# A four-stage graph network: edge slots scattered into node tables before the closing stages

**Profile.** How to read it: one execution, slowest core, us unless ns; L and a number is a source line. 1 busy time by engine, 2 the same in 40 slices (tenths; PEclk the granted TensorE clock), 3 DMA queues, 4 the chain that set the end, 5 groups by cost and what they waited for, 6 DMA issues and landing times. The chain is left out here.

```text
span 3656.9 us, 52253 instructions
## 1 busy us (share of the span) xinstructions
PE 2986.3 (82%) x15696; PEld 2089.8 (57%) x15696; DVE 2338.1 (64%) x6465; ACT 2262.2 (62%) x4991; POOL 1783.5 (49%) x1712
## 2 busy tenths in 40 slices
PE   0398768999867888788799999987775899998986
PEld 0276556778655565555576766665564444443664
DVE  2677646466777778787867676678864233333776
ACT  0277567666546676666677777777762444444885
POOL 0278767746654555566368786867165000000333
PEclk9999889899988998888899999999996999999998
DMA  3275496657663221222146565656275223332996
GB/s 103 70 217 156 123 275 191 186 165 211 182 176 93 61 62 59 66 63 66 49 146 202 166 187 166 189 161 178 85 217 169 67 88 107 107 110 84 320 323 228
DMA packets 663908, 536.78 MB, mean 147 GB/s; under 512 B 58143, under 2 KB 548227, under 8 KB 663487
## 3 DMA queue, kind: packets, MB, share of 16 engines
q1 hardware_dynamic: 618834, 455.92, 41.2%
q0 software_dynamic: 44800, 77.54, 8.3%
HBM read 333.83 MB, written 207.37 MB: 148 GB/s over the span
## 5 line engine op out<-in xcount | busy, mean ns | idle before, releaser
L1044 POOL DMA_INDIRECT arena<-mpn_table,idx x400 | 437.4, 1094 | 127.7 <-issue 113.8
L1031 ACT ACTIVATE dense_x<-dense_rows,dense_shift,dense_rstd 128x128 f32<-128x128 f32 x880 | 359.8, 486 | 24.8 <-DVE dense_shift L1024 23.3
L644 PE MATMUL bank<-ident,arena 128*128 128x128 f32 x1700 | 264.3, 294 | 113.1 <-DMA arena<-mpn_table,idx 26.5
L2212 ACT ACTIVATE hidden<-bank,bn 128x512 f32<-128x512 f32 (+1 forms) x246 | 190.8, 776 | 266.7 <-PE bank L669 256.9
L1740 DVE TENSOR_TENSOR arena<-arena 128x512 f32<-128x512 f32 x350 | 276.7, 797 | 83.0 <-ACT arena L1556 44.6
L2227 DVE BATCH_NORM_STATS2 ystat<-bank 128x6 f32<-128x512 f32 (+1 forms) x123 | 85.7, 697 | 366.6 <-PE bank L669 366.6
L644 PEld LDWEIGHTS bank<-ident,arena 128*128 128x128 f32 x1700 | 211.6, 152 | 178.9 <-issue 128.6
L1550 ACT COPY arena<-bank 128x512 f32<-128x512 f32 x375 | 211.3, 582 | 136.1 <-PE bank L644 77.9
L1745 DVE TENSOR_TENSOR_SCAN arena<-arena 128x512 f32<-128x512 f32 x192 | 261.6, 1363 | 30.2 <-ACT arena L1556 22.6
L656 PE MATMUL bank<-bias,ones_bf 128*128 128x512 bf16 (+1 forms) x519 | 205.5, 396 | 68.7 <-ACT dense_cols L1556 19.9
L2243 POOL TENSOR_TENSOR small<-small 128x1 f32<-128x1 f32 x1 | 0.6, 562 | 534.9 <-DVE small L2273 534.9
(11 more groups left out here) (303 smaller groups left out, 8135.2 us busy)
## 6 DMA issues: line engine op xcount, KB each, us to landing
arena<-keep_row SPq DMA_DIRECT2D x225, 256.0 KB, 4.9
mpn_table<-arena SPq DMA_DIRECT2D x150, 256.0 KB, 3.4
arena<-gcn_table SPq DMA_DIRECT2D x125, 256.0 KB, 3.6
gcn_table<-arena SPq DMA_DIRECT2D x100, 256.0 KB, 3.4
arena<-mpn_table SPq DMA_DIRECT2D x100, 256.0 KB, 4.1
dense_rows<-in_x SPq DMA_DIRECT2D x97, 256.0 KB, 3.9
x_nodes<-dense_x SPq DMA_DIRECT2D x97, 256.0 KB, 3.5
z_rows<-x_nodes SPq DMA_DIRECT2D x97, 256.0 KB, 3.0
```

What stands on the lines that cost most here:

```text
L644: ins = nc.tensor.transpose(bank[:, j * P:(j + 1) * P], src[0:P, j, :], ident[0:P, 0:P])
L1031: ins = nc.scalar.activation(to[0:P, j, :], rows_[0:P, j, :], ACTF.Identity, bias=shift[:, j:j + 1], scale=rstd[:, j:j + 1])
L1044: return nc.gpsimd.indirect_dma_start(out=to, out_offset=None, in_=frm, in_offset=bass.IndirectOffsetOnAxis(ap=index, axis=0))
L2212: ins = nc.scalar.activation((h0, h1)[c][u][:, 0:C], psum[b][:, 0:C], ACTF.Relu, bias=bn[:, b_t1 + c:b_t1 + c + 1], scale=bn[:, b_s1 + c:b ...
```

**Timings so far.**

| what | value |
|---|---|
| median time (3 runs) | 3653.63 us (3651.81 to 3660.58) |
| the profiled execution: time, span | 3658.53 us, 3656.9 us |
| busy: TensorE (PE) | 2986.3 us, 82% |
| busy: VectorE (DVE) | 2338.1 us, 64% |
| busy: ScalarE (ACT) | 2262.2 us, 62% |
| busy: GpSimd (POOL) | 1783.5 us, 49% |
| moved by DMA | 536.78 MB, mean 147 GB/s |

**Task.**

```python
# L0: three GCN layers; L1: GAT with 4 heads; L2: four message rounds; L3: GINE
msg = relu(h[src] + edge_attr)
aggr = segment_sum(msg, dst, n)
z = (1.0 + eps) * h + aggr
z = relu(batchnorm(z @ W1, g1, b1))      # mean and variance over all nodes
z = z @ W2
z = relu(batchnorm(z, g2, b2))
x = layernorm(h + (z + h))
```

**Change tried.** Five things. (1) Each dense group also stores (1 + eps) times its rows to a new table `z_nodes` (a GpSimd step `zeta`, a store `zst`). (2) At the start of the MLP, GpSimd scatters the slots' z rows into `z_nodes` and then their x3 rows into `x3_nodes`, so that MLP and last pass run over the 98 node groups alone, and both the scatter over `out` and the correction of the statistics go away. A load of node rows waits for as many slot groups as its nodes need (`need_i`). The rows pass through `kept_rows`. (3) The GAT phase has four groups in flight (`UA` 4) with 13 pieces of the arena each. (4) The ranks of dense groups are spread until the end of the last phase and drawn together within each phase. (5) Which groups' y stays on chip is chosen anew: 55 of the 98 node groups stay, where 25 slot groups and 30 node groups did.

```diff
-        UD, US, UF, UG, UA, UM = 7, 4, 3, 4, 3, 6
+        UD, US, UF, UG, UA, UM = 7, 4, 3, 4, 4, 6
...
-            d, rank = "dense", 2000 + k if k < NG * 2 // 5 else GE + (k - NG * 2 // 5) * (EG + ME + EG // 2) / (NG - NG * 2 // 5)
+            d, rank = "dense", 2000 + k if k < NG * 2 // 5 else GE + (k - NG * 2 // 5) * (EG + ME + EG) / (NG - NG * 2 // 5)
+            if rank < 2000:
+                rank = rank // EG * EG + 0.25 * EG + 0.45 * (rank % EG)
...
+            add((d, "zeta", k), "POOL", 1.3, -5, (d, "norm3", k))
+            add((d, "zst", k), "SP", 0.4, rank, (d, "zeta", k), lag=3.6)
...
+                        if step == "zeta":
+                            pool.wait_ge(S("normed"), turn["dense", "norm3", k])
+                            nc.gpsimd.tensor_scalar(nm(dT1[u])[0:P, 0:J, :], dX[u][0:P, 0:J, 0:D], eps1[0:P, 0:1], None,
+                                                    ALU.mult).then_inc(S("zetas"), 1)
...
-        UT, KEPT_OF, KEPT_AT = 5, 10, (0, 3, 6)
-        slots_first = list(range(NG, NG + EG)) + list(range(NG))
...
+        UT, EARLY = 5, NG - EG
+        early = [g for g in range(EARLY) if g % 5 in (0, 3)]
+        kept = {g: n for n, g in enumerate(early + list(range(EARLY, NG)))}
...
+        for k in range(EG):
+            add(("put", "zin", k), "SP", 0.4, -100, lag=3.6)
+            add(("put", "z", k), "POOL", 5.2, 2 * k, ("put", "zin", k), lag=3.5)
+            add(("put", "x3in", k), "SP", 0.4, 500, ("mlp", "load", NG * 2 // 5 + k), ("put", "z", k), lag=3.6)
+            add(("put", "x3", k), "POOL", 5.2, 100 + k, ("put", "x3in", k), ("put", "z", EG - 1), lag=3.5)
...
+                            if g < 8 or g % 4 == 0:
+                                upto = g if g < 8 else min(g + 3, NG - 1)
+                                need = sp.value_load(need_i[0:1, upto:upto + 1], min_val=1, max_val=EG)
+                                sp.wait_ge(S("slots_put"), need + S.base["slots_put"] if S.base["slots_put"] else need)
...
-                            sp.dma_start(zR[u][0:P, 0:J, :], rows_of(x3_nodes, z_slots, g)).then_inc(S(f"z_in{u}"), 16)
+                            sp.dma_start(zR[u][0:P, 0:J, :], rows_of(z_nodes, g)).then_inc(S(f"z_in{u}"), 16)
...
+                @block.gpsimd
+                def _(pool):
+                    for table, name, passed in ((z_nodes, "z", 16), (x3_nodes, "x3", 32)):
+                        for k in range(EG):
+                            pool.wait_ge(S(f"put_in{k}"), S.at(f"put_in{k}", passed))
+                            tick(pool)
+                            for j in range(4):
+                                nc.gpsimd.indirect_dma_start(
+                                    out=table, in_=put_rows(k)[:, j, :], in_offset=None,
+                                    out_offset=bass.IndirectOffsetOnAxis(ap=dst_s[:, 4 * k + j:4 * k + j + 1], axis=0),
+                                    bounds_check=N - 1, oob_is_err=False).then_inc(S(f"scattered{k % 3}"), 16)
+                            if k:
+                                arrived(pool, name, k - 1)
+                        arrived(pool, name, EG - 1)
...
-            if g < NG:
-                add((l_, "out", i), "SP", 0.4, i, (l_, "lower", i), lag=3.6)
-                add((l_, "done", i), "SP", 0.1, i, (l_, "out", i), *([(l_, "done", at[g - 1])] if g else []))
-            else:
-                add((l_, "scatter", i), "POOL", 5.0, i, (l_, "lower", i), *([(l_, "scatter", at[g - 1])] if g > NG else []))
+            add((l_, "out", i), "SP", 0.4, i, (l_, "lower", i), lag=3.6)
```

More of the change, by code:

```diff
@@ L1 @@
+import math
 import numpy as np
@@ L161, in build @@
         x3_nodes = dram("x3_nodes", [N, D])
-        y_cols = dram("y_cols", [D, N + EP])
+        z_nodes = dram("z_nodes", [N, D])
+        y_cols = dram("y_cols", [D, N])
         ident = sb("ident", [128, 128])
@@ L174, in build @@
         V1 = sb("V1", [D, 2, D])
-        V1n = sb("V1n", [D, 2, D])
         V2 = sb("V2", [D, 2, D])
@@ L370, in _ @@
                     S("cum")
-                    ch.after(nc.vector.tensor_scalar(eps1[:, :], eps1[:, :], 1.0, None, ALU.add))
-                    nc.vector.tensor_scalar(V1n[:, :, :], V1[:, :, :], eps1[:, 0:1], None, ALU.mult).then_inc(S("cum"), 1)
+                    nc.vector.tensor_scalar(eps1[:, :], eps1[:, :], 1.0, None, ALU.add).then_inc(S("cum"), 1)
                     dve.wait_ge(S("cum_p"), S.at("cum_p", 1))
@@ L535, in _ @@
                     sp.dma_start(nT[:, :], as_tiles(sorted_dst, 1)).then_inc(S("tiles_in"), 16)
-                    with nc.allow_non_contiguous_dma(reason="last slot of each group"):
-                        sp.dma_start(top_i[:, :], sorted_dst[0:EP].rearrange("(k w) -> w k", w=GC)[GC - 1:GC, :]).then_inc(S("tiles_in"), 16)
+                    with nc.allow_non_contiguous_dma(reason="first slot of each group"):
+                        sp.dma_start(first_i[:, :], sorted_dst[0:EP].rearrange("(k w) -> w k", w=GC)[0:1, :]).then_inc(S("tiles_in"), 16)
                     sp.dma_start(pT[1:ET, :], sorted_dst[127:EP - 1].rearrange("(t p) -> t p",
@@ L612, in _ @@
                     ch.after(nc.vector.tensor_tensor(idx_own[:, :], cols[:, 5, :], slot_f[:, :], ALU.add))
[L613 to L616, removed]
+                    ch.after(nc.vector.tensor_tensor(begun[:, :, :], first_f[:, :].unsqueeze(1).to_broadcast([1, NG, EG]),
+                                                     edge_f[:, :].unsqueeze(2).to_broadcast([1, NG, EG]), ALU.is_lt))
+                    ch.after(nc.vector.tensor_reduce(need_f[:, :], begun[:, :, :], AX.X, ALU.add))
+                    ch.after(nc.vector.tensor_scalar(need_f[:, :], need_f[:, :], 1.0, None, ALU.max))
+                    ch.after(nc.vector.tensor_copy(need_i[:, :], need_f[:, :]))
                     ch.close()
@@ L708, in build @@
             add((d, "h1", k), "PE", 0.9, rank, (d, "xc", k), fills=1)
-            add((d, "h1r", k), "ACT", 0.7, rank, (d, "h1", k), empties=["h1"])
+            add((d, "h1r", k), "ACT", 0.7, rank, (d, "h1", k), (d, "zst", k - UD), (d, "store", k - UD), empties=["h1"])
             add((d, "h2", k), "PE", 0.9, rank, (d, "h1r", k), fills=1)
@@ L946, in build @@
             ROW = 4 * (D + 1)
-            arena = tmp("arena", [128, US * 5 * ROW + UG * 6 * ROW])
-            assert UA * 14 * ROW <= US * 5 * ROW + UG * 6 * ROW and UM * 6 * ROW <= US * 5 * ROW + UG * 6 * ROW
+            PIECES = US * 5 + UG * 6 + UF * 3
+            arena = tmp("arena", [128, PIECES * ROW])
+            assert UA * 13 <= PIECES and UM * 6 <= PIECES
             def pieces(first, count, per):
@@ L969, in build @@
             gG, gD, gX0, gK, gA, gO = pieces(US * 5, UG, 6)
-            aG, aD, aK, aS0, aS1, aS2, aA, aM, aC0, aC1, aX, aY, aE, aF = pieces(0, UA, 14)
-            aSoft = [arena[:, (14 * u + 3) * ROW:(14 * u + 6) * ROW].rearrange("p (s w) -> p s w", w=ROW)[:, :, 0:GC] for u in range(UA)]
+            aG, aD, aK, aS0, aS1, aS2, aA, aM, aC1, aX, aY, aE, aF = pieces(0, UA, 13)
+            aC0 = aK
+            aSoft = [arena[:, (13 * u + 3) * ROW:(13 * u + 6) * ROW].rearrange("p (s w) -> p s w", w=ROW)[:, :, 0:GC] for u in range(UA)]
             mG, mT, mA, mD, mK, mX = pieces(0, UM, 6)
             aR = [tmp(f"gat_inverse{u}", [128, 4, HEADS]) for u in range(UA)]
-            fX, fY = ([tmp(f"own_{n}{u}", [128, 4, D]) for u in range(UF)] for n in ("rows", "scaled"))
-            fS = [tmp(f"src_rows{u}", [128, 4, D]) for u in range(UF)]
+            fX, fY, fS = ([nm(t) for t in ring] for ring in pieces(US * 5 + UG * 6, UF, 3))
             slots_of = tmp("slots_of", [128, 2 * GC])
@@ L1065, in build @@
                     gain_turn[phase, key[2]] = n + 1
+            zeta_turn = {key[2]: n + 1 for n, key in enumerate([key for key in order["POOL"] if key[1] == "zeta"])}
             res3_turn = {key[2]: n + 1 for n, key in enumerate([key for key in order["DVE"] if key[0] == "src" and key[1] == "res3"])}
@@ L1077, in dense @@
                             sp.dma_start(nm(dG[u])[0:P, 0:J, :], node_rows(a["x"], k)).then_inc(S(f"dense_in{u}"), 16)
+                        elif step == "zst":
+                            sp.wait_ge(S("zetas"), zeta_turn[k])
+                            sp.dma_start(node_rows(z_nodes, k), nm(dT1[u])[0:P, 0:J, :]).then_inc(S(f"dense_out{u}"), 16)
                         else:
@@ L1586, in dense @@
                         P, J = shape(k)
+                        if step == "h1r" and k >= UD:
+                            act.wait_ge(S(f"dense_out{u}"), 32 * (k // UD))
                         if step == "norm1" and k >= UD:
                             act.wait_ge(S("gram_added"), turn["dense", "gram", k - UD])
-                            act.wait_ge(S(f"dense_out{u}"), 16 * (k // UD))
                         chain_step("dense", step, k, nm(dG[u]), dT0[u], dT1[u], dX[u][:, :, 0:D], dL, u, P, J)
@@ L1989, in build @@
         for u in range(UD):
```

(74 more changed lines are left out.)

91 lines of the change are left out of this document (32 added, 59 removed).

**Outcome.** Run time went down by 2.9%.

The changed kernel took 3553.18 us (median of 4 runs, 3548.4 to 3564.15) against 3657.11 us for the kernel before on the same chips: a ratio of 0.9713, 95% interval 0.9696 to 0.973. It is 104 us faster, where 3485 us, 169 to 172 us less, had been forecast.

The account below looks back on a forecast made before the run. TensorE was taken to set the MLP's rate, and the last pass to keep its DMA rate. The terms summed as 3654 - 80 - 65 + 15 - 40 = 3484, forecast as 3485 us, between 3410 and 3560.

Parts of the forecast that it names:

- The MLP: MLP statistics: 98 groups instead of 123 need 105 us less; waiting for scattered slot rows loses 20 to 25; leaves 80.
- The last pass: Final pass over 98 groups: about 63 MB instead of 80 at the same rate, scatter's tail gone, 65 us less.
- The zeta pass: Edge phases: one more GpSimd pass per dense group, about 1.19 us each, 117 in all, of which 15 us lost.
- The GAT phase: GAT groups, one every 26.5 us with three in flight: a fourth gives 1 to 2 us each, 40 in all.
- The rival: Edge phases: 117 us of GpSimd land in full, drawn ranks cost 60, GAT gains nothing: 3685 us; chance of slower 0.04.

**Why the prediction was half right.**

The direction was right, and the time fell inside the range of 3410 to 3560 us, near its upper end: 3553.2 us measured, 3485 forecast. The kernel became 104 us faster because the two closing stages, with 98 groups instead of 123, gave back 155 us, while the dense and edge phases ahead of them took 48 us more. The closing stages were forecast well (145 us). The phases ahead were not: a net 25 us were to go there, and that the time still fell inside the range is owed to its width.

**The MLP: right.** Forecast was 80 us: 25 groups of 4.2 us fewer, less a late start because node groups wait for the scattered slot rows. That loss was put down to the first nine groups; in the trace nearly all of it lies ahead of the first one. Measured from the end of the edge phases to the first ReLU of the last pass, the stage went from 544.9 to 464.4 us, 80.5 less, and TensorE's first instruction came 35.8 us after the end of the edge phases, where it had been 14.6: 21 us of late start, with 20 to 25 forecast.

**The last pass: right, a little short.** Forecast 65 us, measured 74 (279.4 to 205.2 us). It had been reckoned at an unchanged DMA rate; DMA moved the 63 MB that were forecast at 307 GB/s, where it had been 282.

**The zeta pass (GpSimd multiplies each dense group's rows by 1 + eps for z_nodes): the step that failed.** The forecast said 15 us for one more GpSimd pass per dense group, because GpSimd was busy about half the time. The main cause of the missing gain is this pass: with it taken out of the timetable (and the x3 rows stored in its place) the changed kernel took 3478.5 us instead of 3553.2. So the pass, with the order of steps that it brings, costs 75 us, 60 more than the term said. Three things went into the error:

- Its length was taken from a neighbour, 1.19 us. It took 1.59 us. With the pass cut to one column (0.30 us) and no instruction moved, the kernel took 3522.5 us: 31 us of the 75 are its own execution.
- The busy share was read in the GAT phase, where it was 233 of 400 us, 58% rather than half. In the message rounds GpSimd was already busy 517 of 690 us, not counting some 0.3 us between two gathers.
- The pass was costed as time on one engine. The other 44 us lie between the kernel with the pass cut to one column and the one without it, which do nearly the same work in a different order. With zeta in the timetable, 42 dense groups were finished in the message rounds, where TensorE is 89% busy, and 11 in the last phase; without it, 36 and 16. How much the order can do is shown by the same steps with zeta placed one group later and no wait before it any more: 3692.2 us, 139 us slower.

What in the order costs the 44 us stays open. The pass also holds a tile of the dense path's ring of seven until it is stored, and a buffer of its own made the kernel 27 us faster (3526.1 us). But ScalarE waited for that store only 2.2 us in all in the changed kernel, and 8.5 us in the one that was 139 us slower, so the hold is not shown to be the cost as a wait. GpSimd stood 102 us before the pass for its input, and what that costs by itself was not separated either. A run that only told the timetable a price of 1.6 us instead of 1.3, with the same work, took 3538.3 us, 15 us less, so differences of that size between two timetables prove nothing.

**The GAT phase: shorter, as forecast, but its worth wrong in this kernel.** Forecast were 40 us from a fourth group in flight. The phase does shrink, from 715 us with three to 679 with four. But the whole kernel took 3553.2 us either way: in the shorter phase 13 dense groups were finished instead of 19, and the rest had to be done later. The dense groups fill TensorE's gaps, and a phase that ends sooner takes gaps away. Once zeta is out, the fourth group and the new ranks together do pay: 3478.5 us with both, 3531.4 without. The two were not separated there.

The edge phases' +47.7 us can be walked in three steps, each by the end of the edge phases in the trace of a run: before 2832.6 us; with the second store and the new layout but neither zeta, nor the ranks, nor the fourth group 2859.5 (+27); with ranks and fourth group 2809.9 (-50); with zeta 2880.2 (+70). What the +27 are made of (the store, the earlier wait of the first ReLU, the new arena, the order) stays open, and no term of the forecast covered it. Taken in this sequence, the forecast missed 27 us that it had no term for and 55 us of zeta, and was 10 us too careful on the ranks and the fourth group together.

**The rival** had the kernel at 3685 us if the GpSimd time landed in full and the ranks hurt. Its first part came true by two thirds or so: 75 us, where it had 117. That the fourth GAT group gains nothing came true as long as zeta is in place. The 60 us for the ranks did not: with the ranks of before the kernel took 3536.0 us, 17 us less, hardly more than two orders of equal work differed by.

**What to carry to other kernels.**

Cost an added step in three ways: the engine's time in the busiest phase it falls into, not in the average one; its own measured length, not a neighbour's; and what it does to the order of all other steps, which here was worth as much as its own length or more (44 us against 31). Before a wait is named as the cause, read how long the engine stood at it. In a kernel that fills one stream's gaps with another's work, a shorter phase is worth only what it doesn't push into a fuller one: compare the end of both streams, and count the filler per phase. Where a program orders the steps, run variants with equal work and another order first; here one was 15 us faster and another 139 us slower. What the work alone costs is told by a run that keeps every step in its place, as the one with the pass cut to one column did.

**What the runs showed of the hardware.**

A GpSimd pass with one tensor input and a per-partition scalar (128x512 f32) took 1.59 us in the median, while one with two tensor inputs of the same size took 1.19 us on the same engine in the same kernel, and the scalar form over a single column took 0.30 us. The Trainium skill, GPSIMD Engine Reference, section 4.1 (Engine selection), calls GpSimd about two times slower than VectorE for elementwise work with two inputs and "roughly line-rate" with one. For two inputs the trace roughly agrees: an addition of the same row `c_all` to 128x512 f32 took 0.68 us on VectorE (L1763) and 1.19 us on GpSimd, 1.7 times as long. For one it does not: the form with one tensor input and a scalar read from memory was the slower of the two on GpSimd, so the measurement decides.

The scatters into z_nodes took 0.97 us each on GpSimd, and the next began 0.30 us after; the 37 us that TensorE mostly stood for them had a granted clock of 0.50, that is 1.2 GHz, and the 411 us behind them 0.99.
